# Attention maxima taken 1024 scores at a time, and the second tile's turned maxima copied by ScalarE

## What was changed

A piece of the maxima of phases 1 and 2 is now all 1024 scores of a head: two matmuls fill banks 2 and 3, and one VectorE instruction reads both and writes the maximum straight to `mcol`, so the instruction that joined two halves (`top`) is gone for these phases. The two banks are one buffer: the next piece can be written when the one before is reduced. Score steps go in pairs, each pair in the order scores of two steps, one piece of maxima, value products of two steps, where the two pieces of 512 lay one in front of each value product or behind it. The turned maxima of the second query tile are copied to the queries by ScalarE instead of VectorE and come through bank 0. `TURN_LATE` is 2 pieces of 1024 instead of 5 of 512, and phases 1 and 2 are one list, so that no pause lies between the maxima of phase 1 and those of phase 2.

```diff
 TURN_AFTER = 3
-TURN_LATE = 5
+TURN_LATE = 2
...
-    def maxima(f):
+    def maxima(*phases):
 
         steps, pieces, turns = [], 0, []
-        early = f == 0
-        for s, g, j, k in itertools.product(range(2 if early else 1), range(NG), range(G), range(1 if early else 2)):
-            steps.append(("max", G * g + j, s) if early else ("max", f, G * g + j, k))
-            pieces += 1
-            while turns and turns[0][0] <= pieces:
-                g1 = turns.pop(0)[1]
-                steps.append(("mturn", f, g1))
-                if f == LATE:
-                    steps.append(("scale_first", g1))
-            if s + k == 1 and j == G - 1:
-                steps.append(("top", f, g))
-                if f == LATE:
-                    steps.append(("factor", g))
-                turns.append((pieces + (TURN_AFTER if early else TURN_LATE), g))
-        for at, g in turns:
-
-            steps += [("pause", f)] * (at - pieces) + [("mturn", f, g)]
+
+        def turned(f, g):
+            steps.append(("mturn", f, g))
             if f == LATE:
                 steps.append(("scale_first", g))
+
+        for f in phases:
+            early = f == 0
+            for s, g, j in itertools.product(range(2 if early else 1), range(NG), range(G)):
+                steps.append(("max", G * g + j, s) if early else ("max", f, G * g + j))
+                pieces += 1
+                while turns and turns[0][0] <= pieces:
+                    turned(*turns.pop(0)[1:])
+                if (s or not early) and j == G - 1:
+                    steps.append(("top", f, g))
+                    if f == LATE:
+                        steps.append(("factor", g))
+                    turns.append((pieces + (TURN_AFTER if early else TURN_LATE), f, g))
+        for at, f, g in turns:
+
+            steps += [("pause", f)] * (at - pieces)
+            turned(f, g)
             pieces = at
         return steps
 
-    early, late = maxima(0), maxima(1) + maxima(LATE)
+    early, late = maxima(0), maxima(1, LATE)
...
-                elif at == 1 and NG * f + g:
-                    add(("accT", f - (g == 0), (g - 1) % NG))
-                elif (f, g, at) == (1, 0, 3):
-                    add(("attT", 0))
-                elif (f, g, at) == (1, 0, 5):
-                    add(("proj", 0))
-                elif (f, g, at) == (1, 1, 3):
-                    add(("turn", "a", NC, 0))
-                    statistics("a", NC)
-        done += n
+        for e in range(done, min(done + RUN, len(steps))):
+            add(("s", e))
+        for e in what:
+            if isinstance(e, int):
+                feed(late, e, "max1")
+            elif e[0] == "early":
+                feed(early, len(early), "max0")
+            else:
+                add(e)
+        if done >= LAG:
+            for e in range(done - LAG, done - LAG + RUN):
+                sums(e)
+            between(done - LAG + RUN - 1)
+        done += RUN
 
     end = NC - 1
-    score(2)
-    values(end - 1, (0,))
-    add(("norm", NT - 1))
-    add(("stats", "b", end, TC - 1))
...
-    for j in range(TC):
-        values(end, (j,))
-        score(1)
-        feed(late, 1, "max1")
-    while late:
-        score(1)
-        feed(late, 1, "max1")
-    score(len(steps) - done + LAG)
+    pair(("v", end - 1, 0), ("norm", NT - 1), ("stats", "b", end, TC - 1), ("mean", "b", end))
+    pair(("v", end - 1, 1), ("root", "b", end), 1)
+    pair(("v", end - 1, 2), ("early",))
+    pair(("v", end - 1, 3), ("rows", "b", end), ("turn", "b", end, 0))
+    pair(("turn", "b", end, 1))
+    pair(1)
+    pair(("k", end, 0))
+    pair(("k", end, 1), ("k2", end, 0), ("k2", end, 1), ("stack", end))
+    for j in range(0, TC, 2):
+        pair(("v", end, j), 1, ("v", end, j + 1))
+    while done < len(steps) + LAG:
+        pair(1)
+    assert not late
     first, second = NC, NC + 1
...
@@ -331,8 +328,10 @@
         elif e[0] == "s" or e[0] == "v" and e[1] >= NC - 2:
             banks[e] = (4 + used[8] % 4,)
             used[8] += 1
-        elif e[0] == "mturn" and e[1] == 0:
+        elif e[0] == "mturn":
             banks[e] = (0,)
+        elif e[0] == "max1":
+            banks[e] = (2, 3)
         elif e[0] in rings:
...
             if kind == "mturn":
-                return mrow_ready, MTURN[event] + 1
+                return (mrow_late, MTURN[event] + 1 - NG) if what[0] else (mrow_ready, MTURN[event] + 1)
             if kind == "accT":
...
                                          scale=SCALE).then_inc(factor_ready, 1)
+                elif kind == "mturn" and what[0]:
+                    t, g = what
+                    act.wait_ge(top_turned, MTURN[event] + 1)
+                    if t == LATE:
+
+                        act.wait_ge(qk_done, GROUP_END[LATE - 1, g])
+                    nc.scalar.copy(Q[PARTS:SCORE, 1, G * g:G * g + G, :],
+                                   ps[PARTS:SCORE, bank_of(event), :].rearrange("p (j q) -> p j q", j=G)).then_inc(mrow_late, 1)
                 elif kind == "attT":
                     t = what[0]
...
-                    f, h, k = what
+                    f, h = what
                     v_.wait_ge(max1_full, MAX1[event] + 1)
-                    scores = ps[:, bank_of(event), :]
-                    dst = mxp[:, f, h, k:k + 1]
-                    last = masked_max(scores, CH * k, CH, dst) if f == LATE else nc.vector.tensor_reduce(dst, scores, AX.X, ALU.max)
+                    first, last = BANKS[event]
+                    scores = ps[:, first:last + 1, :].rearrange("p b s -> p (b s)")
+                    dst = mcol[:, f, h:h + 1]
+                    last = masked_max(scores, 0, HALF, dst) if f == LATE else nc.vector.tensor_reduce(dst, scores, AX.X, ALU.max)
                     last.then_inc(max1_free, 1)
-                elif kind == "top":
+                elif kind == "top" and what[0] == 0:
                     t, g = what
-                    if t:
-                        v_.wait_ge(max1_free, MAX1["max1", t, G * g + G - 1, 1] + 1)
-                    else:
-                        v_.wait_ge(max0_free, max(n for e, n in MAX0.items() if e[1:] == (G * g + G - 1, 1)) + 1)
-                    nc.vector.tensor_reduce(mcol[:, t, G * g:G * g + G], mxp[:, t, G * g:G * g + G, :], AX.X, ALU.max).then_inc(top_ready, 1)
-                elif kind == "mturn":
-                    t, g = what
+                    v_.wait_ge(max0_free, max(n for e, n in MAX0.items() if e[1:] == (G * g + G - 1, 1)) + 1)
+                    nc.vector.tensor_reduce(mcol[:, t, G * g:G * g + G], mxp[:, G * g:G * g + G, :], AX.X, ALU.max).then_inc(top_ready, 1)
+                elif kind == "mturn" and what[0] == 0:
+                    g = what[1]
                     v_.wait_ge(top_turned, MTURN[event] + 1)
-                    if t == LATE:
-
-                        v_.wait_ge(qk_done, GROUP_END[LATE - 1, g])
...
+                    f, h = what
                     if MAX1[event] == 0:
                         pe.wait_ge(q_stacked[1], Q_STACK)
-                    if event == ("max1", LATE, 0, k):
-                        pe.wait_ge(k_stacked[2 + k], K_STACK)
-                        pe.wait_ge(ones_loaded[2 + k], 16)
                     bank_free(event)
                     r = PARTS if f == LATE else P
-                    nc.tensor.matmul(ps[:, bank_of(event), :], Q[0:r, 1, h, :], K[2 * (f - 1) + k][0:r, h, :], start=True,
-                                     stop=True).then_inc(max1_full, 1)
+                    for k, bank in enumerate(BANKS[event]):
+                        if event == ("max1", LATE, 0):
+                            pe.wait_ge(k_stacked[2 + k], K_STACK)
+                            pe.wait_ge(ones_loaded[2 + k], 16)
+                        mm = nc.tensor.matmul(ps[:, bank, :], Q[0:r, 1, h, :], K[2 * (f - 1) + k][0:r, h, :], start=True, stop=True)
+                    mm.then_inc(max1_full, 1)
...
                     if n == 0:
-                        pe.wait_ge(mrow_ready, NG * f + g + 1)
+                        if f:
+                            pe.wait_ge(mrow_late, NG * (f - 1) + g + 1)
+                        else:
+                            pe.wait_ge(mrow_ready, g + 1)
```

More of the change, by code:

```diff
@@ L217, in make_order @@
     done = 0
-    def score(n):
-        nonlocal done
[L222 to L231, removed]
-                elif at == 1 and NG * f + g:
-                    add(("accT", f - (g == 0), (g - 1) % NG))
-                elif (f, g, at) == (1, 0, 3):
-                    add(("attT", 0))
-                elif (f, g, at) == (1, 0, 5):
-                    add(("proj", 0))
-                elif (f, g, at) == (1, 1, 3):
-                    add(("turn", "a", NC, 0))
-                    statistics("a", NC)
-        done += n
@@ L243, in make_order @@
-    end = NC - 1
-    score(2)
-    values(end - 1, (0,))
-    add(("norm", NT - 1))
-    add(("stats", "b", end, TC - 1))
[L248 to L260, removed]
```

(62 more changed lines are left out.)

## The computation

```python
x = x + 0.5 * ffn(layernorm(x))
x = x + attention(layernorm(x))
x = x + 0.5 * ffn(layernorm(x))

# attention, for each head of 16
scores = Q @ K.T / sqrt(16)                  # 2048 x 2048
scores = where(causal, scores, -inf)
attn = softmax(scores)                       # row maximum, exp, row sum
out = attn @ V                               # then all heads @ Wo.T

# ffn: 256 -> 1024 -> 256, relu squared, plus an expert product scaled by the sum of the top two gates,
# then a layer norm with gamma and beta
```

## Where the time went without the edit

| what | value |
|---|---|
| time, median of 3 runs (lowest to highest) | 282.19 us (281.92 to 283.31) |
| span of the profiled execution, slowest core | 279.1 us |
| spans of the eight cores | 276.1 to 279.1 us |
| PE busy (TensorE) | 259.3 us, 93% |
| DVE busy (VectorE) | 178.2 us, 64% |
| ACT busy (ScalarE) | 131.7 us, 47% |
| POOL busy (GpSimd) | 43.2 us, 15% |
| share of PE in the chain of waits | 66% |
| share of DVE in the chain of waits | 13% |

### One profiled run, no edit

The page is one execution under the profiler, slowest core; times in us unless marked ns, Lnnn a source line. Parts: engine busy times, 40 slices in busy tenths (PEclk is TensorE's granted clock), DMA queues, the critical chain, the costliest instruction groups (busy, mean ns, idle before and its releaser), DMA issues.

```text
span 279.1 us, 6017 instructions; the slowest of 8 cores (276.1 to 279.1 us)
## 1 busy us (share of the span) xinstructions
PE 259.3 (93%) x2292; PEld 199.7 (72%) x2292; DVE 178.2 (64%) x514; ACT 131.7 (47%) x295; POOL 43.2 (15%) x110
## 2 busy tenths in 40 slices
PE   7999999999989999999799989899999999879893
PEld 7988887879876788866488868675556454447782
DVE  0445579534767566887458996448977889952223
ACT  2377145962325762216751045564557554347520
POOL 5001200016000052000044531031111101120100
PEclk9999999999999999999999999999999999999998
DMA  5999111398860227700019820439200000000001
GB/s 119 349 215 190 71 33 46 93 195 193 133 113 1 75 71 145 127 0 2 0 29 205 153 40 2 115 115 186 43 4 2 2 2 2 0 4 4 2 0 38
DMA packets 15820, 21.76 MB, mean 78 GB/s; under 512 B 3056, under 2 KB 14064, under 8 KB 15408
## 3 DMA queue, kind: packets, MB, share of 16 engines
q1 hardware_dynamic: 15792, 21.38, 35.0%
HBM read 15.48 MB, written 3.80 MB: 69 GB/s over the span
## 4 chain that ended last, share of the span: by engine, by line
PE 66%; DVE 13%; SPq 6%; issue 5%; DMA 5%; ACT 4%; POOL 0%; DVEq 0%; ACTq 0%; POOLq 0%
PE ps L1176 23%; PE ps L1250 18%; PE ps L1364 7%; PE ps L1318 6%; DMA mask<-in_need_row 5%; PE ps L1348 5%; DVE ps L982 3%; PE ps L1308 2%; PE ps L1168 1%; SPq L616 1%; PE ps L1344 1%; DVE stat L1043 1%; DVE y L1041 1%; DVE yh L1049 1%; ACT relu L823 1%
## 5 line engine op out<-in xcount | busy, mean ns | idle before, releaser
L1250 PE MATMUL ps<-wd,hT 128*128 128x256 f32 x256 | 58.1, 380 | 0.0
L1176 PE MATMUL ps<-xT,wall 128*128 128x512 f32 x192 | 51.8, 415 | 0.7 <-DVE mxp L982 0.6
L1250 PEld LDWEIGHTS ps<-wd,hT 128*128 128x128 f32 x256 | 48.0, 190 | 6.2
L982 DVE CUSTOM_DVE_ANT_0 ps<-ps,mask 128x512 f32<-128x512 f32 x64 | 43.5, 702 | 2.8 <-PE ps L1318 2.6
L1176 PEld LDWEIGHTS ps<-xT,wall 128*128 128x128 f32 x192 | 35.9, 189 | 8.6 <-DVE mxp L982 0.9
L895 ACT ACTIVATE pr<-ps 128x512 f32<-128x512 f32 (+3 forms) x64 | 28.2, 498 | 19.9 <-PE ps L1348 19.6
L1318 PE MATMUL ps<-K,Q 128*128 128x512 bf16 (+1 forms) x64 | 24.7, 388 | 2.6 <-DVE mxp L982 0.9
L1348 PE MATMUL ps<-Q,K 128*128 128x128 bf16 (+6 forms) x384 | 26.2, 206 | 0.0
L1086 DVE TENSOR_REDUCE mxp<-ps 128x1 f32<-128x512 f32 x32 | 21.6, 689 | 6.8 <-PE ps L1318 6.3
L1176 PE MATMUL ps<-wall,xT 128*128 128x264 f32 (+1 forms) x132 | 24.7, 324 | 0.8 <-ACT moe L833 0.5
L1348 PEld LDWEIGHTS ps<-Q,K 128*128 128x128 bf16 x384 | 22.0, 98 | 4.4
(11 more groups left out here) (124 smaller groups left out, 379.1 us busy)
## 6 DMA issues: line engine op xcount, KB each, us to landing
k_parts_d<-parts SPq DMA_DIRECT2D x8, 384.0 KB, 3.1
K<-k_parts_d SPq DMA_DIRECT2D x4, 768.0 KB, 9.0
raw_x<-in_xT SPq DMA_DIRECT2D x8, 256.0 KB, 6.4
K<-ones SPq DMA_DIRECT2D x4, 512.0 KB, 5.9
K<-k_parts_d SPq DMA_DIRECT2D x4, 512.0 KB, 11.6
raw_u<-in_up_w SPq DMA_DIRECT2D x4, 256.0 KB, 6.4
wd<-in_down_w SPq DMA_DIRECT2D x1, 1024.0 KB, 8.6
x<-in_x SPq DMA_DIRECT2D x2, 512.0 KB, 8.0
```

What stands on the lines that cost most here:

```text
L982: return nc.vector.tensor_tensor_reduce(scores, scores, mask[:, first:first + w], 1.0, LOWEST, ALU.add, ALU.max, dst)
L1176: mm = nc.tensor.matmul(dst, lhs(a, k), rhs(b, k), start=(n == 0), stop=(n == 3 * len(chunks) - 1))
L1250: mm = nc.tensor.matmul(ps[:, bank_of(ring), 0:D], hid[:, i, P * j:P * j + P], wd[:, i, :], start=(i == 0), stop=(i == IC - 1))
```

## Timing with the edit

Run time went up by 0.99%.

The changed kernel took 284.93 us (median of 7 runs, 284.04 to 285.63) against 282.19 us before (7 runs); the ratio is 1.0099, with a 95% interval of 1.0073 to 1.0126. It is slower by about 2.7 us, outside the range that I gave. A few executions fell into a slower state, whatever the kernel: ratios and intervals leave them out, the medians given are of all executions. The profiled execution spans 282.3 us on its slowest core (279.1 us before).

The account below looks back on a forecast made before the run. In the attention stretch TensorE was taken as the limit, VectorE close behind, and near its end the maxima. 282.2 - 3 (idle time back) + 1.5 (single buffer) = 280.7 us, stated as 280.8 us, range 278.6 to 283.4 us.

Parts of the forecast that it names:

- The late waits for the queries go: Near the attention stretch's end, turned maxima reach the queries earlier; about 3 us of TensorE's 3.48 us idle time comes back.
- A pair takes 1.95 to 2.1 us afterwards: Score-step pairs with maxima: matmuls, 1024-wide reduction and hand-overs set the period; costs nothing to 4 us, most likely 1.5 us.
- TensorE is the limit, VectorE close behind: In the attention stretch TensorE bounds the time with VectorE close behind; near its end the maxima do.
- ScalarE's copies cost nothing: Copies of turned maxima moved to ScalarE, below 60% busy there, should cost nothing; VectorE is rid of the 0.71 us copy.
- The strongest way to the other side: Fused reduction costs twice that of 512, TensorE waits 0.15 us and more per pair, over 4 us; time near 283.7 us.

## Looking back

### Why the prediction was wrong

The changed kernel took 284.93 us against 282.19 us before, where I had said 280.8 us and 0.48 for faster. The main cause is the single buffer that the 1024-wide piece makes of two banks: TensorE and VectorE take turns on it, and a pair of score steps with a piece can't be shorter than two matmuls, one reduction and the hand-overs, 1.93 us. With all matmuls kept and only one of the two banks reduced (half of the maxima left out), the time fell by 5.9 us to 279.06 us. With two reductions and each bank handed back by itself it fell by 2.8 us to 282.13 us, the level of before, although VectorE then had more to do.

The forecast was 3 us back and 1.5 us paid. In the attention stretch, measured between ScalarE's copies of the first and the last group's sums, the profiles give this account. It took 80.14 us before. With only the pause between the phases' maxima taken out it took 78.32 us, 1.8 us less. With all of the change, but the exponential of the factors one piece later in ScalarE's queue, it took 80.14 us, 1.8 us more. With that exponential where the change has it, 81.12 us, 1.0 us more. And on most cores, where the clock fell too, about 82.4 us, 1.3 us more. That is 2.3 us lost, where I had 1.5 us gained. In the timed runs the last two of these steps, together 1.5 us, are not certain: 283.40 us with the exponential later, at a ratio to before of 1.0049 (1.0000 to 1.0097), against 1.0099 (1.0073 to 1.0126).

- *The late waits for the queries go, about 3 us back.* The mechanism was right, the size was not. The two groups near the end that held these waits fell from 13.78 to 9.14 us, 4.6 us. But much of it is work moved forward. The kernel before with nothing changed but its pause taken out gained 1.8 us in the stretch and none that the timed runs show (281.44 us, ratio 0.9985, 0.9947 to 1.0023).
- *A pair takes 1.95 to 2.1 us afterwards, at best the period of before, so the single buffer costs 1.5 us over 28 pairs.* This step failed. The period itself was 1.92 to 2.02 us, and the reduction 1.23 us where I had 1.25 to 1.4 us. The base was wrong: I measured the period of before only in the masked groups near the end (1.96 us) and took it for all. A masked group of 8.10 us did stay, at 8.09 us. But beside the unmasked maxima a group took 7.00 us, 1.75 us a pair, and became 7.70 us; and with each bank handed back by itself the same layout needed only 6.05 us. The pairs and ScalarE's copies together had made that room, and the buffer took it. That the 1.8 us lost net lie near my 1.5 us is luck: they are the difference of a gain that I hadn't counted and a price that was larger.
- *TensorE is the limit, VectorE close behind.* In a masked group this held (TensorE busy for 7.90 of 8.10 us). Beside the unmasked maxima VectorE was busy for 6.47 of 7.00 us and TensorE for 6.63 us. When the 0.7 us copies went from VectorE to ScalarE and from banks 2 and 3 to bank 0, with TensorE's work unchanged, groups of 7.11 and 7.00 us fell to 6.67 and 6.55 us. In pairs, with one bank reduced, TensorE passed groups in 5.90 and 5.96 us, 1.48 us a pair. Whether VectorE's time or the banks set the 7.00 us, and what the grouping in pairs gives by itself, no run shows.
- *ScalarE's copies cost nothing.* In the changed layout they even gained: with the copies back on VectorE, through the same bank, the changed kernel took 289.28 us. In the layout of before the same move was no gain (283.81 us, ratio 1.0087, 1.0048 to 1.0127), and why is open. What I priced at nothing without looking at it was the order of ScalarE's queue: its exponential of the factors waited up to 2.19 us for VectorE's last reduction, with the copy of the sums behind it, for which TensorE waited 1.67 us (1.38 us before). This is the 1.0 us above.
- *Not foreseen: the clock.* After that wait TensorE's granted clock fell on seven of eight cores, 1.3 to 1.5 us each. With the exponential later no core showed it there.
- The strongest way to the other side that I named, TensorE waiting 0.15 us and more for the banks in every pair and over 4 us in all, is near what happened (5.4 us in all), though not for the reason given: the fused reduction didn't cost twice that of 512, TensorE's own pair was shorter.

One piece of the accounts is open: the attention stretch explains 1.0 us on the core that kept its clock and 2.2 to 2.5 us on five others. The other two cores lost 1.5 us more in the stretch's first part, 13.1 instead of 11.6 us, at a clock of 0.66 for 5 us. Two cores each show this in the profiles of the two kernels that differ from the changed one only in who copies the turned maxima or in the place of the exponential, and none in those of the other five kernels. Its cause is open.

### What to carry to other kernels

Fusing two instructions that empty two buffers saves the fixed cost of one (0.16 us here), but makes one buffer of two; work out the cycle fill + empty + hand-overs and compare it with the shortest period that the other engine would have without the wait, in each stage by itself. A pause in a schedule is capacity: whatever is moved into it must be paid there. And in a queue that runs in order, look at what stands behind a wait, not only at what waits.

### What the runs showed of the hardware

**A reduction's cost.** 512 columns from PSUM took 0.692 us (the median) and 1024 took 1.223 us: 0.531 us for 512 more, 1.04 ns a column, and 0.16 us fixed. The Trainium skill, "Vector Engine (DVE) Microarchitecture Reference", section 5.2, has 1.0417 ns a column for built-in operations; the slope agrees with this trace. It has about 75 ns fixed after queue overlap; here 0.16 us are left, in reductions that mostly wait for a matmul, and here the measurement decides.

**The clock after a wait.** Busy time by stretch in the changed kernel, core 7 (PEclk is the third number from the end):

```profile
244.00:246.00 2.00, 0.43 (x12) 0.32 (x10) 1.50 (x5) 0.40 (x3) 0.61 (x3) 1.00 0.00 0
246.00:247.00 1.00, 0.89 (x23) 0.70 (x24) 0.00 (x0) 0.53 (x2) 0.91 (x3) 1.00 0.00 0
247.00:248.00 1.00, 0.85 (x29) 0.75 (x26) 0.86 (x5) 0.59 (x3) 0.16 (x1) 0.85 0.00 0
248.00:251.00 3.00, 3.00 (x40) 2.07 (x36) 0.14 (x2) 1.50 (x3) 0.00 (x0) 0.50 0.02 5
```

TensorE was idle for most of two microseconds, worked again, and then the granted clock fell from 1.00 (2.4 GHz) to 0.50 (1.2 GHz) for over 3 us. Core 3 had the same wait and kept its clock (a line of its timeline, then its busy time by stretch):

```profile
242.39 0.63 PE L1377 MATMUL ps<-pr,V 128*17 128x128 f32 x16 [1.68 <-ACT sums L908]
...
244.00:254.00 10.00, 9.16 (x259) 7.26 (x251) 2.11 (x11) 6.96 (x21) 0.00 (x0) 1.00 0.02 4
```

The Trainium skill, "TensorE: Matmul & The Clock Gate", part 1, says that the throttled clock is the default state and that activity releases it. The rows of core 7 agree, at 1.2 GHz after an idle stretch; those of core 3 show that the wait by itself doesn't decide. On the seven cores the wait of 1.7 us was so followed by a loss of 1.3 to 1.5 us.

**A stop of all engines behind a busy DMA.** With one bank of two reduced, core 5, by stretch:

```profile
190.00:199.00 9.00, 8.87 (x169) 5.07 (x167) 4.56 (x8) 6.61 (x17) 1.40 (x7) 1.00 1.03 169
199.00:200.00 1.00, 0.04 (x1) 0.00 (x0) 0.69 (x1) 0.34 (x1) 0.58 (x3) 1.00 0.15 16
200.00:202.00 2.00, 0.00 (x0) 0.00 (x0) 0.00 (x0) 0.00 (x0) 0.00 (x0) 0.87 0.01 0
202.00:206.00 4.00, 3.36 (x36) 1.98 (x40) 0.56 (x3) 1.08 (x2) 0.00 (x0) 0.50 0.03 6
```

TensorE stood still for 3.6 us in front of a value product whose weights had long been written, and the profile names nothing that it waited for ("issue"). The stop lasted 1.4 to 3.8 us on six of eight cores, just after a stretch in which the DMA engines were busy all the time (share 1.03) with the last keys; the kernel with two reductions for each piece has it too (1.8 to 3.5 us on seven cores), and a fall of the clock could follow, as here. It is why with one bank reduced the time fell by only 5.9 us, where the attention stretch of the core without the stop was 8.7 us shorter than the changed kernel's shortest. The Trainium skill, "Runtime: NRT & Kernel Launch", section "Instruction fetch mechanics", says that an engine's sequencer fetches its instructions by DMA in blocks while it executes. A block held up by the loads of the keys would look like this, but no run separates it from other causes.
